# Waits and the place of a reciprocal in an attention loop, in a two-block transformer layer on eight cores

### Which function is being tuned?

```python
x = layernorm(x + attn(x, Wqkv_w, Wqkv_b, out_w, out_b))
x = layernorm(x + ffn(x, Wa, Wp, w_std, w_rec))      # a second causal attention

# in both, for each head:
scores = q @ k.T / sqrt(128)
scores = where(causal, scores, finfo.min)
attn = softmax(scores, axis=-1)
ctx = attn @ v                                        # then an output projection
```

### What was edited?

The broadcast matmul waits for the two bias copies instead of all earlier ScalarE work. The sampling copies of a head's statistics wait for the last statistics matmul that read the same buffers instead of all earlier TensorE work. In a head's first window the reciprocal is issued one chunk later, behind that window's last mask.

```diff
                 tok_bcmm = P.do("tensor", (lambda t: t.matmul(
                     bc_ps[:, :], ones_rf[0:1, 0:128], recl[:, :], start=True, stop=True)),
-                    waits=[tok_recip, tok_bcast_copy, P.tok("ac")], inc="mm")
+                    waits=[tok_recip, tok_bcast_copy,
+                           st.tok_mbias[0], st.tok_mbias[1]], inc="mm")
...
             tok_ksub = P.do("vector", (lambda v, h=h, hb=hb: v.tensor_copy(
                 ksub[hb][:, :], ksub_src(h))),
-                waits=kv_ready + [P.tok("mm")], inc="ve")
+                waits=kv_ready + [st.prev_stats[hb]], inc="ve")
             tok_qsub = P.do("vector", (lambda v, hb=hb: v.tensor_copy(
                 qsub[hb][:, :], qh[hb][:, 0:S:16])),
-                waits=[tok_qh[hb], P.tok("mm")], inc="ve")
+                waits=[tok_qh[hb], st.prev_stats[hb]], inc="ve")
...
+            st.prev_stats[hb] = tok_stats
...
+            prev_stats = [None, None]
...
-                    if cc == (2 if w <= 1 else 0) and len(pending_norm) == 1 \
-                            and pending_norm[-1][5] is None:
+                    if cc == (3 if w == 0 else 2 if w == 1 else 0) \
+                            and len(pending_norm) == 1 and pending_norm[-1][5] is None:
                         emit_recip()
```

### Where does the old version spend its time?

The page is one execution under the profiler, slowest core; times in us unless marked ns, Lnnn a source line. Parts: engine busy times, 40 slices in busy tenths (PEclk is TensorE's granted clock), DMA queues, the critical chain, the costliest instruction groups (busy, mean ns, idle before and its releaser), DMA issues.

```text
span 3665.3 us, 32381 instructions; the slowest of 8 cores (3616.9 to 3665.3 us)
## 1 busy us (share of the span) xinstructions
PE 2809.6 (77%) x10566; PEld 975.7 (27%) x10566; DVE 996.4 (27%) x1751; ACT 1044.3 (28%) x1850; POOL 109.5 (3%) x174
## 2 busy tenths in 40 slices
PE   1578773787778878990999777899777877778698
PEld 0233320222222223440444322344112222222243
DVE  0111121444444442332000000000444444444243
ACT  0000011554445442230111111111444544444122
POOL 1000000000000000001000000000100000000100
PEclk8787765888888888995999888899788888888799
DMA  9532357000000006997877567895300000000764
GB/s 159 102 72 62 69 95 136 22 18 22 22 22 22 18 16 150 215 241 125 155 174 175 139 146 154 167 207 161 72 21 22 24 17 22 22 22 12 176 186 145
DMA packets 516114, 348.70 MB, mean 95 GB/s; under 512 B 347760, under 2 KB 497264, under 8 KB 507760
## 3 DMA queue, kind: packets, MB, share of 16 engines
q10 hardware_dynamic: 174336, 167.78, 15.9%
q1 hardware_dynamic: 248672, 119.05, 13.3%
q0 software_dynamic: 92944, 59.79, 12.7%
HBM read 287.33 MB, written 75.50 MB: 99 GB/s over the span
## 4 chain that ended last, share of the span: by engine, by line
PE 61%; DMA 21%; issue 6%; DVE 5%; ACT 5%; SPq 1%; POOL 1%; DVEq 0%; ACTq 0%; POOLq 0%
PE proj_ps L850 10%; PE proj_ps L301 8%; DMA vtok<-vstage 8%; PE c1op_ps L616 6%; PE c2op_ps L616 6%; PE a2c_ps L529 5%; PE a2l_ps L526 5%; PE a1c_ps L529 4%; PE a1l_ps L526 4%; PE a2s_ps L500 3%; PE a1s_ps L500 3%; PE a2bc_ps L413 2%; PE a1bc_ps L413 2%; DMA x2t_win<-x2t_spill 2%; ACT a2ptile L509 2%
## 5 line engine op out<-in xcount | busy, mean ns | idle before, releaser
L850 PE MATMUL proj_ps<-x2t_win,wagrp 128*128 128x512 bf16 x3072 | 706.4, 394 | 203.5 <-issue 89.6
L509 ACT ACTIVATE a1ptile<-a1s_ps,a1mbias 128x512 bf16<-128x512 f32 (+3 forms) x640 | 386.5, 623 | 365.4 <-PE a1s_ps L500 362.0
L509 ACT ACTIVATE a2ptile<-a2s_ps,a2mbias 128x512 bf16<-128x512 f32 (+3 forms) x640 | 386.4, 623 | 309.5 <-PE a2s_ps L500 305.9
L850 PEld LDWEIGHTS proj_ps<-x2t_win,wagrp 128*128 128x128 bf16 x3072 | 307.5, 101 | 602.4 <-issue 270.0
L301 PE MATMUL proj_ps<-xT,wqT 128*128 128x512 bf16 x1152 | 318.6, 449 | 152.3 <-DMA wqT<-wqrows 99.4
L526 PE MATMUL a1l_ps<-a1ptile,ones_c 128*1 128x512 bf16 (+3 forms) x640 | 237.1, 370 | 150.5 <-DVE a1ptile L515 108.4
L526 PE MATMUL a2l_ps<-a2ptile,ones_c 128*1 128x512 bf16 (+3 forms) x640 | 235.3, 368 | 100.5 <-DVE a2ptile L515 58.1
L529 PE MATMUL a1c_ps<-a1ptile,vtok 128*128 128x512 bf16 (+3 forms) x640 | 245.0, 383 | 0.0
L529 PE MATMUL a2c_ps<-a2ptile,vtok 128*128 128x512 bf16 (+3 forms) x640 | 243.3, 380 | 0.0
L616 PE MATMUL c1op_ps<-outwT,c1ctx_win 128*128 128x512 bf16 x1024 | 234.1, 382 | 0.0
L500 PE MATMUL a1s_ps<-a1qh,kt 128*128 128x512 bf16 (+3 forms) x640 | 229.3, 389 | 0.4 <-ACT a1mbias L459 0.4
(11 more groups left out here) (134 smaller groups left out, 1773.8 us busy)
## 6 DMA issues: line engine op xcount, KB each, us to landing
x2t_win<-x2t_spill ACTq DMA_DIRECT2D x48, 2048.0 KB, 10.4
qf_spill<-qstage SPq DMA_DIRECT2D x128, 128.0 KB, 1.9
c1x_win<-x ACTq DMA_DIRECT2D x16, 1024.0 KB, 10.7
x_spill<-c1y_rows SPq DMA_DIRECT2D x16, 1024.0 KB, 10.9
c2x_win<-x_spill ACTq DMA_DIRECT2D x16, 1024.0 KB, 10.4
out<-c2y_rows SPq DMA_DIRECT2D x16, 1024.0 KB, 8.8
wagrp<-wa POOLq DMA_DIRECT2D x32, 480.0 KB, 17.5
wqrows<-wqkv POOLq DMA_DIRECT2D x18, 512.0 KB, 6.2
```

Source lines behind the costliest of these rows:

```text
L509: s.activation(ptile[sb_i][:, 0:n], sp[:, (q0 - w * 512):(q0 - w * 512) + n], AF.Exp, bias=mbias[:, hb:hb + 1])),
L850: last = t.matmul(pst[:, :], wg[:, c * (GF * 128) + g_in * 128: c * (GF * 128) + (g_in + 1) * 128], x2t_win[wbx][:, c * SW2:(c + 1) * SW2] ...
```

### How fast was the old version?

| What | Value |
|---|---|
| time, median of 2 runs | 3679.73 us (3655.14 and 3704.32) |
| time of the profiled execution | 3666.9 us |
| span of its slowest core | 3665.3 us (the other cores: 3616.9 to 3651.6) |
| TensorE matmul busy | 2809.6 us, 77% |
| ScalarE busy | 1044.3 us, 28% |
| VectorE busy | 996.4 us, 27% |

### What happened to the run time?

The edit saved 1.7% of the run time.

The kernel after takes 3601.62 us (median of 11 runs, 3572.28 to 3751.62); the kernel before now stands at 3709.56 us (median of 10 runs, 3649.62 to 3886.89). The medians and spans count every run; the ratio leaves out runs in which one die ran disturbed at a lower clock, and it is 0.9827 with a 95% interval of 0.9769 to 0.9885. So about 1.7% is gained, less than the 2.1% between the forecast's 3604 us and 3679.73 us, though the interval holds both.

The account below looks back on a forecast made before the run. TensorE sets the pace in the attention blocks and idles there for semaphores. Removed idle of 54 us plus 17 us for overlap make about 70 us, all on the path; likeliest 3604 us, range 3560 to 3642.

Parts of the forecast that it names:

- The wait for the exponential: Broadcast matmul of the softmax denominator: idle of 1.08 us and twice 0.30 us per head, 54 us for 32 heads, all on path.
- The overlap term: Same broadcasts: matmuls overlap, so the true delay is some 0.2 us longer than the idle shown, 17 us for 96 places.
- The step from the sum to the time: From about 70 us, all on the path, to a likeliest 3604 us; faster by over 2% got 0.53.
- The later reciprocal: VectorE, a head's first window: brings nearly nothing, since the sampling copies stand behind it and one TensorE idle stretch only moves.
- The clock neither ate the gain nor doubled it: TensorE's clock around the stall: falling sooner or recovering later leaves 3675 us; recovering some microseconds earlier brings 3560 us.
- The forecast's way to the other side: One unbroken TensorE idle stretch makes the clock fall sooner or recover later, eating 2 us per head, leaving 3675 us.

### Why was the prediction right in its mechanism and wrong in the size of its terms?

The change gained about 1.7% (ratio 0.9827, 0.9769 to 0.9885), and its main cause is the broadcast matmul that no longer waits for the newest exponential. With that edit alone the two attention blocks took 63.4 us less, as a mean of the eight cores of one profiled execution of each kernel, counted from the start of a block's first statistics matmul to the start of its last broadcast; the whole change took 67.2 us off them. With the other edits alone, the later reciprocal and the loosened sampling copies, it was 3.1 us.

| Kernel | both attention blocks, mean of 8 cores | against before |
|---|---|---|
| before | 1690.1 us | |
| after | 1622.9 us | -67.2 |
| broadcast edit alone | 1626.7 us | -63.4 |
| broadcast edit alone, and not for a head's first such broadcast | 1667.3 us | -22.8 |
| reciprocal and copies alone | 1687.0 us | -3.1 |
| after, with the first window's reciprocal moved behind the statistics | 1588.1 us | -102.0 |

Where it went in a head is read from the start times in the timelines (second block, the profiled core, mean of 13 heads):

| Stretch of a head | before, us | after, us |
|---|---|---|
| statistics to the first score of the second window | 2.88 | 2.88 |
| first to third score, with the first broadcast between | 4.09 | 2.97 |
| third score to the second broadcast | 8.96 | 8.69 |
| to the score behind the third broadcast | 9.20 | 8.83 |
| to the score behind the fourth broadcast | 11.50 | 11.16 |
| to the next head's statistics | 14.62 | 14.45 |
| whole head | 51.25 | 48.98 |

- **The wait for the exponential was real and on the path: right.** The forecast took the idle time before the broadcast for time lost in full. A head has three such places: one in its second window and one in each of the two later windows. The scores that TensorE has behind the broadcast start after it in the trace, so while the broadcast stood there, they stood too. The idle shown, 1.08 us at the first place and 0.30 us at the two later ones, came back almost exactly: 1.12, 0.37 and 0.34 us.
- **The overlap term was the mis-sized step.** The forecast added some 0.2 us to each of 96 places, 17 us in all (0.18 us each), because two overlapping matmuls take less than the sum of the durations shown. The stretches above give 0.04 to 0.07 us beyond the idle shown, some 5 us in all (32 x 0.15). With the waits gone, a broadcast still starts 0.32 us after the context matmul ahead of it. The Trainium skill, in "Perfetto Trace Analysis", section "Summary: the profiler window per engine type", says that the end reported for a TensorE instruction is an estimate; the trace agrees, since one broadcast matmul is shown with 0.66 us and two with 1.09 us together. The overlap in these shown ends did not tell what a wait costs; the starts did.
- **The step from the sum to the time failed too.** The sum was about 70 us, 1.9% of 3679.73 us, and the measured blocks bear it out with 63.4 us for that edit alone and 67.2 us for the whole change. The forecast of 3604 us stood 75.7 us below, and so gave the larger chance, 0.53, to a gain of over 2%. The sum itself said less than 2%. That its sum came near is in part luck. Direct delays make 1.83 us a head; two small terms that the forecast did not count, 0.17 and 0.27 us (below), bring it to 2.27, so what it left out, some 14 us over 32 heads, made up for the overlap term, which was some 12 us too large. The 67.2 us are less than 32 x 2.27 = 72.6 us, since a block's first heads gain little: up to the third head's statistics the second block lost only 0.5 us on the profiled core. That 3601.62 us stands so near to 3604 us is luck too: the ratio would take 3679.73 us to 3616 us.
- **The later reciprocal brings nearly nothing: right.** The forecast said that the sampling copies stand behind it on VectorE and that one idle stretch only moves. The idle before the last chunk's row sums went from 2.48 us to none, and the idle before the statistics from 0.93 to 3.37 us: 3.41 against 3.37. A head gained 0.17 us there, and with these edits alone the ratio was 0.997 (0.9918 to 1.0022). Put behind the statistics, the same reciprocal let them start with 0.21 us of idle, and the blocks took another 34.8 us less: its place ahead of the copies had been the limit.
- **The clock neither ate the gain nor doubled it.** The forecast's way to the other side was that one unbroken stall makes the clock fall sooner or recover later. With the reciprocal edits alone the low-clock stretches of the middle heads stayed at 17.1 us. With the broadcast edit alone a low-clock stretch took 13.7 us in 7 of 14 middle heads of the second block on the profiled core, with the whole change in 9 of 14, and the time from the third score to the second broadcast, in which the clock recovers, became 0.27 us shorter. The Trainium skill, in "TensorE: Matmul & The Clock Gate", section "HAM oscillation — how this bites in real kernels", tells of a DMA wait in every tile that throws the clock back each time. The trace agrees in that the clock falls anew in each head, to 0.50 behind the statistics, before and after, though the waits here are for VectorE and ScalarE. Which of them brings the clock down stays open: with the reciprocal moved behind the statistics, and 0.21 us of idle before these, it still fell in each head, for 13.7 us.

Not settled: whether the loosened copies do anything by themselves, which no run tried alone. In the kernel after the reciprocal ends later than the matmuls they used to wait for, so its trace shows no case in which the old wait would have ended last. With the reciprocal moved behind the statistics there is one: a copy starts at 2831.60 and the window's last context matmul only at 2831.97, so the old wait would have held the copy there. What that is worth was not measured.

### What carries over to other kernels?

A wait for all of an engine's work so far costs what that engine happens to be doing; name the instruction that last used the buffer instead, and look for the cost in the idle time that ends with an instruction whose result isn't read. Before moving a long instruction out of one consumer's way, see which consumer stands behind it in its new place: a reciprocal of 3.34 us set free a mask and held up two copies for as long. And forecast the time that the sum gives, with waits sized by start times.

### What did the runs show that was not expected?

In the middle heads of the second block the time taken off is time at the low clock (0.50), even where the wait removed stood at the full clock. With the whole change the spacing of heads fell from 51.25 to 48.98 us and the low-clock time in it from 17.12 to 14.85 us, 2.27 us each; the full-clock time stayed (51.25 - 17.12 = 34.1 us, 48.98 - 14.85 = 34.1 us). Over the block, as a mean of the eight cores, the low-clock time of the trace's clock records fell from 275.1 to 240.4 us, nearly 35 us, while the block lost 34.3 us; with only the later broadcasts loosened, which stand at the full clock, it fell to 263.7 us (11.4) and the block lost 11.0 us. It does not fit as well everywhere: with the reciprocal and copies edits alone the low-clock time fell by 8.9 us and the block lost only 2.1 us. Why the full-clock time of a head stays so constant was not tried.
